# Attention rows of a fused transformer block: other order of the k units, the o and x copies and q unit 0

**Profiler page.** The page is one execution under the profiler, slowest core; times in us unless marked ns, Lnnn a source line. Parts: engine busy times, 40 slices in busy tenths (PEclk is TensorE's granted clock), DMA queues, the critical chain, the costliest instruction groups (busy, mean ns, idle before and its releaser), DMA issues.

```text
span 638.7 us, 11939 instructions
## 1 busy us (share of the span) xinstructions
PE 553.9 (87%) x3296; PEld 423.4 (66%) x3296; DVE 469.0 (73%) x1348; ACT 380.8 (60%) x708; POOL 249.9 (39%) x264
## 2 busy tenths in 40 slices
PE   1589999999999777898888888959899999899996
PEld 0458777677687555675666666646678677677775
DVE  3798998988988544555566555547898998988963
ACT  3346656566474445777777777734656556566553
POOL 2355464554544440212122121113355454554454
PEclk9999999999999888999999999978999999999999
DMA  5300000000000000000000000000000000000001
GB/s 197 102 2 1 2 0 0 0 0 0 0 1 1 1 0 2 1 2 1 0 0 0 0 0 2 2 0 2 0 1 17 16 0 16 16 0 17 18 0 33
DMA packets 5885, 7.21 MB, mean 11 GB/s; under 512 B 856, under 2 KB 5344, under 8 KB 5856
## 3 DMA queue, kind: packets, MB, share of 16 engines
q1 hardware_dynamic: 5424, 5.10, 2.4%
q10 hardware_dynamic: 432, 1.77, 0.8%
HBM read 4.77 MB, written 2.10 MB: 11 GB/s over the span
## 4 chain that ended last, share of the span: by engine, by line
PE 33%; DVE 12%; issue 8%; ACT 7%; POOL 4%; DVEq 1%; ACTq 0%; POOLq 0%
PE pU L1363 3%; PE T L1315 3%; POOL gated_lo L414 3%; PE T L1308 2%; PE pG L1349 2%; PE pC L1243 2%; PE pC L1396 2%; DVE n L1016 2%; PE pG L1144 1%; ACT o_sb L485 1%; PE pG L1146 1%; PE pY L1144 1%; PE pG L1145 1%; PE pU L1146 1%; PE pU L1144 1%
## 5 line engine op out<-in xcount | busy, mean ns | idle before, releaser
L414 POOL TENSOR_TENSOR gated_lo<-gated,gated_hi 128x512 fp32r<-128x512 f32 x144 | 185.3, 1291 | 210.2 <-ACT gated_hi L485 209.1
L547 ACT ACTIVATE silu_g<-pG 128x512 f32<-128x512 f32 x128 | 76.4, 596 | 90.1 <-PE pG L1146 87.2
L485 ACT ACTIVATE gated_hi<-gated 128x512 fp32r<-128x512 f32 x144 | 90.6, 629 | 60.4 <-DVE gated L925 58.5
L889 DVE TENSOR_TENSOR weighted<-pC,silu_g 128x512 f32<-128x512 f32 x128 | 87.4, 683 | 40.3 <-PE pC L1243 15.9
L925 DVE TENSOR_TENSOR gated<-pU,weighted 128x512 f32<-128x512 f32 x128 | 87.4, 683 | 1.1
L1243 PE MATMUL pC<-combine_t,sel_r 128*128 (+1 forms) x128 | 53.0, 414 | 14.3 <-DVE weighted L889 12.9
L1144 PE MATMUL pY<-gated_hi,w_hi 128*128 128x512 f32 x144 | 57.7, 400 | 1.9 <-POOL gated_lo L414 1.9
L1146 PE MATMUL pY<-gated_hi,w_lo 128*128 128x512 f32 x144 | 57.0, 396 | 0.0
L1145 PE MATMUL pY<-gated_lo,w_hi 128*128 128x512 f32 x144 | 56.9, 395 | 0.0
L1144 PE MATMUL pG<-x_hi,w_hi 128*128 (+1 forms) x128 | 55.1, 431 | 0.0
L1144 PE MATMUL pU<-x_hi,w_hi 128*128 (+1 forms) x128 | 53.1, 415 | 0.4 <-DVE gated L925 0.2
(11 more groups left out here) (172 smaller groups left out, 1189.0 us busy)
## 6 DMA issues: line engine op xcount, KB each, us to landing
X<-x_dram SPq DMA_DIRECT2D x8, 256.0 KB, 2.7
out_dram<-X SPq DMA_DIRECT2D x8, 256.0 KB, 2.1
exp_k<-wall_dram ACTq DMA_DIRECT2D x1, 576.0 KB, 5.1
silu_g<-wall_dram ACTq DMA_DIRECT2D x1, 576.0 KB, 6.3
gated<-wall_dram ACTq DMA_DIRECT2D x1, 576.0 KB, 9.0
sel_raw<-pair_sel_dram SPq DMA_DIRECT2D x1, 512.0 KB, 9.0
wqkv_sb<-wqkv_dram SPq DMA_DIRECT2D x1, 192.0 KB, 2.7
rf_raw<-rft_dram SPq DMA_DIRECT2D x12, 2.0 KB
```

Source lines behind the costliest of these rows:

```text
L414: nc.gpsimd.tensor_tensor(gated_lo[:, j % 3], gated[:, j % 3], gated_hi[:, j % 3].bitcast(F32), ALU.subtract).then_inc(gated_lo_done, 1)
L485: return nc.scalar.activation(o, i, ACT.Copy)
L547: nc.scalar.activation(silu_g[:, j % 4], pG[:, j % 2], ACT.Silu).then_inc(silu_done, 1)
L889: tt(weighted[:, j % 2], pC[:], silu_g[:, j % 4], ALU.mult).then_inc(s_used, 1)
```

**Starting point.**

| | before |
|---|---|
| time, median of 3 | 639.76 us |
| time of the profiled execution | 640.62 us |
| its span | 638.7 us |
| PE busy in the span | 553.9 us (87%) |
| DVE busy | 469.0 us (73%) |
| ACT busy | 380.8 us (60%) |
| 235 to 420 us, which holds the attention: PE / ACT / DVE busy | 159.25 / 133.82 / 101.97 us |

**Reference program.**

```python
def feature_map(x, rf):                    # 16 heads of 8, 64 features
    proj = einsum('bhnd,fd->bhnf', x, rf) / sqrt(64)
    return exp(proj - norm(x, axis=-1))
q, k, v = split_heads(layernorm(x) @ w_qkv.T)
q_prime, k_prime = feature_map(q, rf), feature_map(k, rf)
kv = einsum('bhnf,bhnd->bhfd', k_prime, v)
normalizer = einsum('bhnf,bhf->bhn', q_prime, k_prime.sum(axis=2))
out = einsum('bhnf,bhfd->bhnd', q_prime, kv) / (normalizer[..., None] + 1e-06)
x = x + merge_heads(out) @ w_out.T + b_out
```

**Modification.** On TensorE the first two k units of row a+1 are issued at the end of row a, ahead of the qkv product of row a+2, where they stood at the start of row a+1; q unit 0 goes ahead of the k stack transposes. On ScalarE the first two k exponentials go ahead of the splitting of q and k (qk_hi), the o copy ahead of the norms, the norms behind the third k exponential, and the x copy ahead of the last q exponential and the stack copy. No arithmetic is changed.

```diff
--- before.py
+++ after.py
@@ -633,18 +633,19 @@
                 copy(kv_t[:], pU[:, 0, 0:BT]).then_inc(kv_copied, 1)
 
             def row(a, p):
-                if has(a, 1):
-                    qk_hi(a + 1, 0)
-                    qk_hi(a + 1, 1)
                 if has(a, 0):
                     k_features(a, 0)
                     k_features(a, 1)
                 if has(a, 1):
-                    norms(a + 1)
+                    qk_hi(a + 1, 0)
+                    qk_hi(a + 1, 1)
                 if has(a, -1):
                     o_copy(a - 1)
                 if has(a, 0):
                     k_features(a, 2)
+                if has(a, 1):
+                    norms(a + 1)
+                if has(a, 0):
                     k_features(a, 3)
                     q_features(a, 0)
                 if has(a, 1):
@@ -655,11 +656,12 @@
                     q_features(a, 1)
                     q_features(a, 2)
                     kv_copy(a)
+                if has(a, 2):
+                    x_t_copy(a + 2)
+                if has(a, 0):
                     q_features(a, 3)
                 if has(a, 1):
                     stack_copy(a + 1, 0)
-                if has(a, 2):
-                    x_t_copy(a + 2)
 
 
             act.wait_ge(gate_loaded, 16)
@@ -1410,12 +1412,12 @@
                                             start=True, stop=True)
                 last.then_inc(proj_ready, 1)
 
+            def first_k_units(a):
+                pe.wait_ge(qk_even_ready, 2 * a + 1)
+                k_unit(a, 0)
+                k_unit(a, 1)
+
             def row(a, p):
-                if has(a, 0):
-
-                    pe.wait_ge(qk_even_ready, 2 * a + 1)
-                    k_unit(a, 0)
-                    k_unit(a, 1)
                 if has(a, -1):
                     o_product(a - 1)
                 if has(a, 0):
@@ -1425,12 +1427,13 @@
                     k_unit(a, 3)
                 if has(a, -1):
                     transpose_o(a - 1)
+                if has(a, 0):
+
+                    pe.wait_ge(qk_even_ready, 2 * a + 2)
+                    q_unit(a, 0)
                 if has(a, 1):
                     transpose_k_stack(a + 1)
                 if has(a, 0):
-
-                    pe.wait_ge(qk_even_ready, 2 * a + 2)
-                    q_unit(a, 0)
                     kv_product(a, 0, p)
                 if has(a, -1):
                     transpose_on(a - 1)
@@ -1453,6 +1456,8 @@
                     transpose_q_stack(a + 1)
                 if has(a, 0):
                     transpose_kv(a)
+                if has(a, 1):
+                    first_k_units(a + 1)
                 if has(a, 2):
                     qkv_product(a + 2)
 
@@ -1474,6 +1479,7 @@
             pe.wait_ge(y_done, CHUNKS + Y_CREDIT)
 
             pe.wait_ge(rf_ready, 2)
+            first_k_units(0)
             attention(pe, row)
 
             row(ROWS - 2, 0)
```

**Forecast.** The prediction took the attention rows as bound by a loop of waits through TensorE, ScalarE and VectorE; 0.70 + 0.24 - 0.2, about 0.7 us over 14 rows, gave 639.8 - 10 = 630 us, range 625 to 637 us.

**Effect.** Change in run time: -1.2%.

The kernel after the change took 630.84 us (median of 4, 629.5 to 633.8) against 639.29 us before (median of 4, 638.0 to 640.0): ratio 0.9876, 95% interval 0.9834 to 0.9919. The profiled execution's span went from 638.7 to 630.1 us.

A forecast was written before the change was run, and what follows sets the result against it.

The forecast's parts named there:

- the late o copy holds the k stack transposes: ScalarE's o copy stands behind both norms, so TensorE's o transposes and then the k stack transposes start late: 0.70 us a row.
- this is worth 0.70 us a row: With the o copy ahead of the norms, TensorE's k stack transposes start when the norm parts are written, 0.70 us earlier.
- q unit 0 leaves the path and gives 0.24 us: On TensorE, q unit 0 no longer lies between the k stack transposes and the kv product: 0.24 us a row gained.
- 0.2 us a row is lost because the qkv product waits behind k unit 1: On TensorE; k unit 1's bank is freed by the last q exponential, now after the x copy: 0.2 us a row allowed.
- About 0.7 us a row: Net gain per attention row: 0.70 + 0.24 - 0.2, about 0.7 us.
- only the steady rows matter: Some 14 of 16 attention rows have a next row and full period: 14 x 0.7 = 10 us; feed-forward parts untouched.
- 630 us: Whole kernel's time after the change: 639.8 - 10 = 630 us, 8 times in 10 between 625 and 637 us.
- The rival, that the queue on ScalarE delays the split by a pair of exponentials: Split 1.10 us later, outweighing 0.94; costs about 0.2 us a row, near 642 us; slower by over 0.2%: chance 0.07.

**Why the prediction was nearly right in its time, and where its sum was wrong.**

The main cause of the measured outcome is a joint one. Before, ScalarE waited 1.16 us for the qkv product ahead of splitting q and k, and did two k exponentials (1.10 us) after it, so that the o copy came 3.05 us behind the split, behind the norms, and TensorE waited 0.92 us for it. The change puts these exponentials into the wait and the o copy directly behind the squares, 1.71 us behind the split. That leaves TensorE waiting for the norm parts, and q unit 0 drops into that wait. A row takes 10.57 us instead of 11.10. It is shown by the parts: with the k units and their exponentials moved alone a row took 11.11 us, with the o copy ahead of the norms alone 11.31, with q unit 0 moved alone 11.25; the first two together gave 10.82, the three 10.61. With all but the k units' move it was 11.05.

Point by point:

- **That the late o copy holds the k stack transposes, and that moving it frees them:** right, together with the k exponentials' move. After the change the transposes follow the norm parts. With the o copy's move alone they followed them too, but 0.21 us later than before.
- **That this is worth 0.70 us a row:** this is the step that failed, a term mis-sized. The measured gain is 0.23 us: the transposes start 3.95 us behind the split instead of 4.18. The 0.70 goes as follows. It was read from the chain, which counts the transposes from the end of the o transposes on; the timeline has them start 0.16 us earlier, 0.54 us behind the norm parts. After the change they start 0.14 us behind the norm parts rather than at once. And the norm parts are ready 0.17 us later relative to the split (3.81 us behind it, 3.64 before), because the norms now stand behind the o copy and the third exponential. 0.70 - 0.16 - 0.14 - 0.17 = 0.23. The sum treated the transposes as free to start at the moment at which their input was ready, with that input's time unchanged.
- **That q unit 0 leaves the path and gives 0.24 us:** right in place and nearly in size, but only beside the other moves; the sum wrote it as a term of its own. From the start of the transposes to the kv product it took 1.20 us before and 0.98 us after, 0.22 us less: the unit's 0.41 us are gone, but the transposes take 0.98 us to the kv product, where they took 0.79 us to q unit 0. Moved alone the unit only changed places with them, and the row became 0.15 us longer; with the k units' and the o copy's moves it gave 0.21 us.
- **That 0.2 us a row is lost because the qkv product waits behind k unit 1:** wrong in sign. From the third q exponential to the split of the next row it took 3.28 us before (352.48 to 355.76) and 3.20 us after (337.05 to 340.25): 0.08 us gained. After the change the qkv product waits 0.16 us for the stack copy that frees its bank, and k unit 1 holds nothing back.
- **About 0.7 us a row:** measured 0.53 us, and the parts close: 0.23 + 0.22 + 0.08 = 0.53. Two misses cancel in part: 0.47 us too much for the transposes' start, 0.28 us too little for the qkv product.
- **That only the steady rows matter:** missed. The entry grew by 2.0 us, because in row 0 the k units come behind the qkv product, while ScalarE wants their exponentials first; the split of row 1 starts 3.10 us behind its qkv product instead of 0.84. The clock is not the cause of most of it: at the same granted clock of 0.91 the entry took 14.6 us with the k units' and the o copy's moves and 12.85 us before. Rows, entry and exit together give 5.4 us in the two profiles, not 10.
- **630 us:** the time came out at 630.84 us, with 8.45 us between the medians where the sum had 10. In the two profiles 3.2 us of the 8.6 lie outside the attention, 2.3 of them in unchanged instructions ahead of it at a granted clock of 0.95 instead of 0.90, which as far as the runs show is luck. So the time agreed more closely than the sum behind it deserved. The interval of the ratio (0.8 to 1.7%, 5.2 to 10.6 us) includes the 5.4 us of the attention alone.
- **The rival, that the queue on ScalarE delays the split by a pair of exponentials:** it did not happen in the steady rows. In the entry it did, once, where the split came 2.26 us later.

Reading the order of a queue as a cost is what the Trainium skill gives a ground for: "PSUM — Partial Sum Buffer", section "Engine vs sequencer instructions", states that ScalarE's queue is strictly first in, first out. The trace agrees: with the o copy's move alone the squared norms were ready at 335.26 us, and the logarithm that needed them started at 335.91, behind the third exponential.

What stays open: whether the clock ahead of the attention is touched by the change at all. In the profiles it took three values, which fall on kernels with and without the k units' move.

**What to carry to other kernels.**

In a loop in which engines wait for each other in turn, moving one piece forward mostly changes which wait comes last; here three moves that each cost or gave nothing (+0.01, +0.21, +0.15 us a row) together made the row 0.49 us shorter. Before adding up what moves are worth, write down for each what it will wait for next, and take off what the move pushes behind it. A software pipeline's new order also has an entry: look whether its first turn has the work that fills the hole in the others.

**What the runs showed of the hardware.**

The eight k stack transposes took 0.79 us to the start of q unit 0 directly behind the o transposes (348.82 to 349.61 in the kernel before) and 0.81 us after a wait of 0.93 us (with the k units' and the o copy's moves). To the start of the kv product they took 0.98 us after a wait (333.60 to 334.58 in the kernel after) and 0.99 us without one (with q unit 0 moved alone). So the piece that follows made the difference here, not the wait ahead. In the entry the same eight transposes are shown with 1.82 us before and 1.92 us after the change. The granted clock between 245 and 250 us was 0.76 in the profile before and 0.51 in the profile after, about half of full speed, the 1.2 GHz level; two waits of TensorE of 1.19 us each ended there, at 245.10 and 247.06 us. Two kernels without the k units' move (q unit 0 alone, and everything but the k units) ran the whole stretch from 240 to 260 us at 1.00, and their entry took 11.3 and 11.4 us; the other two without it ran that stretch at 0.91, and theirs took 12.85 and 13.1 us.
